# One more tile of each block in wide form: three of four natural tiles against a split vector

## The diff under test

Three of four natural tiles now take the wide form and one the narrow form. `n_high` and `n_low` work on 1536 elements of each partition instead of 1024, in two buffers as before, each larger; `e_hl` and `evec` are cut anew. In the repeated part, `t_wide` stands in the second half of a block rather than the first, but for the last block of a strip; `tS` has two buffers. The spill of `xin` is issued after the store of block 7 instead of block 10, and VectorE prepares its pieces two blocks sooner. In the last strip ScalarE makes two high parts at once ahead of the layer norm's work, and VectorE makes the low part behind its share of that. Memory is laid out anew for it. The diff, cut to its core:

```diff
@@ sync
             for s in range(NBLK):
                 J, i = divmod(s, NB)
                 sp.wait_ge(turned, 2 * s + 2)
                 sp.dma_start(scr[J, i], aT[:, s % SLOTS, :, :]).then_inc(stored[s % SLOTS], 16)
+                if s == NB - 3:
+                    sp.wait_ge(part_beta, NO)
+                    sp.dma_start(pscr, xin[:, :, :]).then_inc(part_out, 16)
                 if s + NAT < NBLK:
                     sp.wait_ge(nat_used, s + 1)
                     load_a(s + NAT)
-                if s == NB:
-                    sp.wait_ge(part_beta, NO)
-                    sp.dma_start(pscr, xin[:, :, :]).then_inc(part_out, 16)
@@ scalar
-                a.activation(n_hi[:, s % 2, :, :], nat[:, s % NAT, 2:4, :], ACT.Copy).then_inc(n_hi_ready, 1)
+                a.activation(n_hi[:, s % 2, :, :], nat[:, s % NAT, 1:TB, :], ACT.Copy).then_inc(n_hi_ready, 1)
...
             def t_copy(J):
                 act.wait_ge(nat_used, NB * J + NB)
                 if J:
                     act.wait_ge(t_row, J)
-                a.activation(tS[:, :], t_ps[:, :], ACT.Copy).then_inc(t_copied, 1)
+                else:
+                    act.wait_ge(consts, 14)
+                if J >= 2:
+                    act.wait_ge(strip_used, 20 * (J - 1))
+                a.activation(tS[:, J % 2, :], t_ps[:, :], ACT.Copy).then_inc(t_copied, 1)
...
+                if p % 2 == 0 and 2 * LAST + 2 <= p + 2 < NU_A and is_split(p + 2):
+                    hi_a(p + 2)
+                    hi_a(p + 3)
                 mid_act(u)
                 if p + 1 < 2 * LAST + 2 and is_split(p + 1):
                     hi_a(p + 1)
-                if 2 * LAST + 2 <= p + 2 < NU_A and is_split(p + 2):
-                    hi_a(p + 2)
@@ vector
-                v.tensor_tensor(n_lo[:, s % NAT, 2:4, :], nat[:, s % NAT, 2:4, :], f32(n_hi[:, s % 2, :, :]),
+                v.tensor_tensor(n_lo[:, s % NAT, 1:TB, :], nat[:, s % NAT, 1:TB, :], f32(n_hi[:, s % 2, :, :]),
                                 ALU.subtract).then_inc(n_lo_ready, 1)
...
             for s in range(NO - 2, LAG - 1):
                 n_low(s)
-                o = s - NO
+                o = s - NO + 2
...
+                mid_dve(u)
                 if 2 * LAST + 2 <= p + 2 < NU_A and is_split(p + 2):
                     lo_a(p + 2)
-                mid_dve(u)
@@ tensor
-                        if do_t and m < 2:
-                            mm(t_of[J % 2][:, k, :], tile, evec[:, 2 * i + m, :],
-                               start=i == 0 and k == 0 and m == 0, stop=False)
+                        if do_t and m == 0:
+                            mm(t_of[J % 2][:, k, :], tile, evec[:, i, :],
+                               start=i == 0 and k == 0, stop=False)
...
-                for c in range(2):
-                    mm(t_ps[:, :], e_hl[:, 2 * i + c, :], n_hi[:, s % 2, c, :], start=i == c == 0, stop=False)
-                    last = mm(t_ps[:, :], e_hl[:, 2 * i + c, :], n_lo[:, s % NAT, 2 + c, :], start=False,
-                              stop=i == NB - 1 and c == 1)
+                for c in range(3):
+                    mm(t_ps[:, :], e_hl[:, 3 * i + c, :], n_hi[:, s % 2, c, :], start=i == c == 0, stop=False)
+                    last = mm(t_ps[:, :], e_hl[:, 3 * i + c, :], n_lo[:, s % NAT, 1 + c, :], start=False,
+                              stop=i == NB - 1 and c == 2)
...
                 products_a(v - 2 * LAG)
-                if h == 0 and s <= NBLK:
+                if h == (0 if s % NB == 0 else 1) and s <= NBLK:
                     t_wide(s - 1)
```

More of the change, by code:

```diff
@@ L127, in sm @@
             top[0] += -(-n // 32) * 32
-            assert top[0] <= 6656
+            assert top[0] <= 5376
             return at(name, off, shape, dt)
@@ L155, in build @@
         rsb = sm("rsb", [P, 2, TB])
-        RING0 = 6656
+        RING0 = 5376
         VW0 = RING0 + SLOTS * 8192
-        NAT0 = VW0 + 15360
+        NAT0 = VW0 + 17920
         T0T0 = VW0 + 40960
@@ L164, in build @@
         NHI0 = HI0 + HA * 4096
-        TS0 = NHI0 + 8192
-        SP0 = TS0 + 2048
-        TF0 = SP0 + 1024
+        SP0 = HI0 + 8192
+        TF0 = NHI0 + 12288
         HEAD0 = RING0 + 11 * 8192
         ETMP0 = RING0 + 12 * 8192
-        assert HI0 + 24576 + arena_base <= SBUF_END
+        assert TF0 + 1024 + arena_base <= SBUF_END and HI0 + 24576 + arena_base <= SBUF_END
         aT = at("aT", RING0, [P, SLOTS, TB, RB])
@@ L180, in build @@
         vw = at("vw", VW0, [P, NT, 2 * P], F32R)
-        e_hl = at("e_hl", VW0, [P, NT // 2, P], F32R)
-        evec = at("evec", VW0 + 10240, [P, NT // 2, D])
-        e_tmp = at("e_tmp", ETMP0, [P, NT // 2, D])
+        e_hl = at("e_hl", VW0, [P, 3 * NB, P], F32R)
+        evec = at("evec", VW0 + 15360, [P, NB, D])
+        e_tmp = at("e_tmp", ETMP0, [P, 3 * NB, D])
         nat = at("nat", NAT0, [P, NAT, TB, RB])
         n_lo = at("n_lo", NAT0, [P, NAT, TB, RB], F32R)
-        n_hi = at("n_hi", NHI0, [P, 2, 2, RB], F32R)
-        tS = at("tS", TS0, [P, RB])
+        n_hi = at("n_hi", NHI0, [P, 2, 3, RB], F32R)
+        tS = at("tS", TT0, [P, 2, RB])
         tT = at("tT", TT0, [P, 2, TB, P], F32R)
@@ L394, in _ @@
             for o in range(NO):
-                mine = slice(4 * o, 4 * o + 4)
-                scaled = tmpw[:, :, :].rearrange("p (a b c) d -> p b a (c d)", b=2, c=2)
-                plain = h0[:, octet(o), :].rearrange("p (a b c) d -> p b a (c d)", b=2, c=2)
+                mine = slice(6 * o, 6 * o + 6)
+                scaled = tmpw[:, :, :].rearrange("p (a m) d -> p a m d", m=TB)
+                plain = h0[:, octet(o), :].rearrange("p (a m) d -> p a m d", m=TB)
                 pool.wait_ge(w_scaled, o + 1)
-                g.tensor_tensor(evec[:, mine, :].rearrange("p (a c) d -> p a (c d)", c=2), scaled[:, 0], plain[:, 0],
+                g.tensor_tensor(evec[:, 2 * o:2 * o + 2, :], scaled[:, :, 0, :], plain[:, :, 0, :],
                                 ALU.add).then_inc(e_ready, 1)
-                g.tensor_tensor(e_tmp[:, mine, :].rearrange("p (a c) d -> p a (c d)", c=2), scaled[:, 1], plain[:, 1],
-                                ALU.add).then_inc(e_ready, 1)
+                g.tensor_tensor(e_tmp[:, mine, :].rearrange("p (a c) d -> p a (c d)", c=3),
+                                scaled[:, :, 1:TB, :].rearrange("p a c d -> p a (c d)"),
+                                plain[:, :, 1:TB, :].rearrange("p a c d -> p a (c d)"), ALU.add).then_inc(e_ready, 1)
                 pool.wait_ge(e_hi, o + 1)
@@ L905, in t_rows @@
                 for k in range(TB):
-                    last = mm(t_of[J % 2][:, k, :], tS[:, k * P:(k + 1) * P], r_sum, start=False, stop=k == TB - 1)
+                    last = mm(t_of[J % 2][:, k, :], tS[:, J % 2, k * P:(k + 1) * P], r_sum, start=False, stop=k == TB - 1)
                 last.then_inc(t_row, 1)
```

## The program it belongs to

```python
h = relu(layernorm(x))                       # x: 5120 x 64
e = concat(p_u * (diag_u * h_u @ W_u) + h_u, p_i * (diag_i * h_i @ W_i) + h_i)
hh = adj @ (adj.T @ e)                       # adj: 5120 x 5120, float32; t = adj.T @ e
x = x + layernorm(hh) * gamma + beta + h
h = relu(layernorm(x))
T0 = h; T1 = adj @ T0; T2 = 2 * adj @ T1 - T0; T3 = 2 * adj @ T2 - T1
x = x + T0 @ w0 + T1 @ w1 + T2 @ w2 + T3 @ w3 + bias
```

## The kernel as it stood

| what | value |
|---|---|
| median of three runs | 1264.3 us |
| the profiled execution's own time | 1267.73 us |
| its span, on which all times of the trace are counted | 1265.9 us |
| busy share of the span: TensorE, its weight loads, VectorE, ScalarE | 96%, 80%, 76%, 74% |
| 200 to 500 us: TensorE, VectorE, ScalarE busy | 300.00, 209.28, 242.09 us |
| 200 to 500 us: DMA share, GB/s by stretches of 100 us | 0.95 to 0.96, 346 to 353 |
| 60 to 100 us: DMA share, GB/s by stretches of 10 or 15 us | 1.03 to 1.04, 413 to 419 |
| 60 to 135 us: TensorE's wait for the first copy into `hacc` | 10.2 us |
| 100 to 110 us: TensorE busy, granted clock | 2.99 us, 0.50 |
| one VectorE `n_lo`, `loA`, `hacc` add in 200 to 500 us | 1216, 1222, 692 ns |
| one ScalarE `hiB` copy, 128 x 2048 | 1910 ns |

### Its profile

The page is one execution under the profiler, slowest core; times in us unless marked ns, Lnnn a source line. Parts: engine busy times, 40 slices in busy tenths (PEclk is TensorE's granted clock), DMA queues, the critical chain, the costliest instruction groups (busy, mean ns, idle before and its releaser), DMA issues.

```text
span 1265.9 us, 18190 instructions
## 1 busy us (share of the span) xinstructions
PE 1209.8 (96%) x7193; PEld 1018.5 (80%) x7193; DVE 961.5 (76%) x806; ACT 930.6 (74%) x875; POOL 118.9 (9%) x120
## 2 busy tenths in 40 slices
PE   5996999999999999999988799999999999999998
PEld 4985889898888888888853577788888888887776
DVE  4344766767767766776677999999888888999997
ACT  3564887788788878887844778787766677777885
POOL 1220000000000000000001033322223200000000
PEclk7997999999999999999998799999999999999999
DMA  7697999999999999999865599999999899999995
GB/s 218 212 415 294 357 348 345 345 356 347 344 350 344 359 344 348 341 364 342 302 241 196 217 424 389 397 399 391 382 364 360 324 351 367 407 417 420 421 421 234
DMA packets 106183, 436.68 MB, mean 345 GB/s; under 512 B 14668, under 2 KB 14708, under 8 KB 66164
## 3 DMA queue, kind: packets, MB, share of 16 engines
q1 hardware_dynamic: 105360, 434.45, 90.1%
q0 software_dynamic: 384, 1.05, 0.2%
q10 hardware_dynamic: 356, 0.02, 0.0%
HBM read 328.01 MB, written 107.48 MB: 344 GB/s over the span
## 4 chain that ended last, share of the span: by engine, by line
PE 87%; DVE 8%; ACT 2%; DMA 2%; issue 2%; POOL 0%; SPq 0%; DVEq 0%; POOLq 0%; ACTq 0%
PE psT L885 14%; PE t_acc L887 11%; PE accs L1034 7%; PE accs L1036 7%; PE accs L1035 7%; PE acc L928 7%; PE acc L929 7%; PE accs L1031 7%; PE accs L1032 6%; DVE loB L797 5%; PE t_ps L898 4%; PE t_ps L899 4%; PE fin L1057 1%; DMA pscr<-xin 1%; PE t_acc L958 1%
## 5 line engine op out<-in xcount | busy, mean ns | idle before, releaser
L797 DVE TENSOR_TENSOR loB<-blkT,hiB 128x2048 fp32r<-128x2048 f32 x210 | 480.3, 2341 | 27.5 <-ACT hiB L608 27.2
L608 ACT ACTIVATE hiB<-blkT 128x2048 fp32r<-128x2048 f32 x210 | 391.5, 1910 | 23.6 <-PE accs L1036 20.7
L885 PE MATMUL psT<-ident,nat 128*128 128x128 f32 x1600 | 344.7, 278 | 0.7 <-DMA nat<-in_adj 0.6
L728 DVE TENSOR_TENSOR loA<-aT,hiA 128x1024 fp32r<-128x1024 f32 x188 | 229.6, 1222 | 93.6 <-ACT hiA L522 93.6
L514 ACT ACTIVATE aT<-psT 128x1024 f32<-128x1024 f32 x200 | 204.4, 1022 | 126.7 <-PE psT L885 126.4
L887 PEld LDWEIGHTS t_acc<-evec,nat 128*128 128x128 f32 x1600 | 238.1, 195 | 17.5 <-issue 0.2
L887 PE MATMUL t_acc<-evec,nat 128*128 128x64 f32 x1600 | 250.2, 251 | 0.0
L885 PEld LDWEIGHTS psT<-ident,nat 128*128 128x128 f32 x1600 | 234.3, 171 | 9.8 <-DMA nat<-in_adj 1.1
L1031 PE MATMUL accs<-hiB,vw 128*128 128x512 f32 x440 | 183.0, 416 | 16.3 <-DVE loB L797 13.6
L522 ACT ACTIVATE hiA<-aT 128x1024 fp32r<-128x1024 f32 x188 | 197.5, 1051 | 1.0 <-PE acc L929 1.0
L928 PE MATMUL acc<-hiA,tT 128*128 128x512 f32 x376 | 164.8, 438 | 12.4 <-DVE hacc L740 10.2
(11 more groups left out here) (118 smaller groups left out, 1085.9 us busy)
## 6 DMA issues: line engine op xcount, KB each, us to landing
blkT<-scr SPq DMA_DIRECT2D x210, 1024.0 KB, 7.2
nat<-in_adj SPq DMA_DIRECT2D x100, 1024.0 KB, 7.4
scr<-aT SPq DMA_DIRECT2D x100, 1024.0 KB, 7.2
xin<-in_x SPq DMA_DIRECT2D x5, 256.0 KB, 8.1
pscr<-xin SPq DMA_DIRECT2D x1, 1280.0 KB, 12.9
part<-pscr SPq DMA_DIRECT2D x1, 1280.0 KB, 5.4
result<-outacc POOLq DMA_DIRECT2D x8, 128.0 KB, 6.1
result<-outacc SPq DMA_DIRECT2D x2, 128.0 KB, 2.0
```

What stands on the lines that cost most here:

```text
L608: a.activation(hiB[:, (n + 1) % HB, :, :], blkT[:, slot, :, :], ACT.Copy).then_inc(b_hi, 1)
L728: v.tensor_tensor(loA[:, s % SLOTS, 2 * h:2 * h + 2, :], aT[:, s % SLOTS, 2 * h:2 * h + 2, :], f32(hiA[:, (splits(p) - 1) % HA, :, :]), AL ...
L797: v.tensor_tensor(loB[:, slot, :, :], blkT[:, slot, :, :], f32(hiB[:, (n + 1) % HB, :, :]), ALU.subtract).then_inc(b_lo, 1)
L885: turned_tile = tp(psT[:, 2 * (u % 2) + kk, m * P:(m + 1) * P], tile, ident[:, :])
```

## Forecast, written ahead of the run

The prediction took TensorE to bound the repeated part, with ScalarE nearly taking its place. It summed 1264.3 - 15 - 11 - 1 + 2 = 1239 us, 8 times in 10 between 1229 and 1252.

## Measured

The kernel now needs 2.3% less time.

The kernel takes 1235.43 us after the change, the median of four runs (1235.16 to 1236.92), against 1264.38 us before (1263.42 to 1266.66): a ratio of 0.9771, 95% interval 0.9754 to 0.9788, or 29 us less.

The account below looks back on a forecast made before the run.

Parts of the forecast that it names:

- Less work on TensorE: Repeated part: four narrow products go and two wide ones come per block, about 0.21 us less, 19 us over 89 blocks.
- ScalarE nearly becomes the bound: Repeated part: ScalarE's copies reach 5.6 us per block beside TensorE's 5.84 us, so 15 us of 19 were counted.
- The spill, counted at 11 us: At the start: issued three blocks sooner, it should end VectorE's 11.8 us wait before the first sum; 11 us gained.
- The waits for blocks: At the start, where DMA is full: some of the sooner spill's gain may turn into these; no separate size given.
- The longer `n_lo` at the start: Filling blocks: `n_lo` of about 1.8 us no longer fits behind turning of about 1.2 us; costs 2 us.
- The last strip, counted at 1 us: Last strip: its new order is worth perhaps 1 us.
- The way to a slower end: ScalarE waits for later `t_wide` before each `n_hi`, delaying TensorE's copies: 0.25 us more per block, about 1275 us; slower 0.06.

## Looking back

### Why the prediction was right

**The main cause.** The kernel became 29 us faster for two reasons above all. TensorE, which bounds the repeated part, has less to do there: with only two tiles of four in wide form and their products back in the first half of a block, the rest of the change kept, the kernel took 1253.15 us instead of 1235.43. And the spill of `xin` no longer holds the first sum: with the spill, and the preparing of it, put back in the old place the kernel took 1249.36 us. The last strip's order adds a third, smaller part: put back, 1240.36 us by the median, with 5.2 us more in its trace between the 89th and the 100th sum. The prediction was 1239 us, in a range of 1229 to 1252.

**Less work on TensorE, counted at 0.21 us per block: right, and a little small.** Ordinary blocks went from 5.94 us to 5.68 us, 0.26 us each. A wide product comes every 0.22 to 0.23 us, as counted. Turning half a block went down by more: from the last product of one half to the first of the next, 300.66 to 302.40 us before and 192.65 to 194.03 us after, so two narrow products fewer save 0.36 us, or 0.18 us each, where the prediction had 0.17. From the 2nd to the 89th sum 16.5 us were won; 15 had been predicted. That the two lie so close has luck in it: more was won in each ordinary block than counted, and more was lost at the ends of the strips, as the next two points show.

**ScalarE nearly becomes the bound: too dark for an ordinary block.** The prediction took 4 us off for this. The five copies were added up from their mean durations, to 5.6 us in a block. In the trace after they are 1.02, 1.05 and 1.49 us long, much as estimated, but ScalarE is busy for only 5.3 us of an ordinary block of 5.68 us (91.4 us in each 100), because a copy starts before the one ahead of it has ended: in one block `aT` runs from 188.63 us for 1.03 us, and the next copy starts at 189.56, 0.10 us early. The Trainium skill, ScalarE: Activation LUTs, What ACT_TABLE_LOAD costs, states that back-to-back activations overlap by about 93 ns; this trace agrees, with the 0.10 us just named. So in the ordinary blocks nothing was lost to a full ScalarE.

**Where the loss was instead: the ends of the strips.** The prediction took these blocks to gain like the others. In both kernels the sum that closes a strip and the two behind it take 18.72 us together (6.83 + 5.94 + 5.95 before, 7.67 + 5.10 + 5.95 after), so three blocks in ten gain nothing: 0.78 us at each of the eight strip ends between the 2nd and the 89th sum, some 6 us. Timeline of the kernel after at a strip's end, ScalarE, VectorE and TensorE:

```profile
205.81 0.60 ACT L499 ACTIVATE tS<-t_ps 128x512 f32<-128x512 f32 x1 [1.06 <-PE t_ps L904]
206.30 1.05 ACT L526 ACTIVATE hiA<-aT 128x1024 fp32r<-128x1024 f32 x1
...
207.38 1.23 DVE L733 TENSOR_TENSOR loA<-aT,hiA 128x1024 fp32r<-128x1024 f32 x1 [2.71 <-ACT hiA L526]
...
208.85 0.69 DVE L749 TENSOR_TENSOR hacc<-acc,hacc 128x512 f32<-128x512 f32 x1 [0.25 <-PE acc L934]
...
209.79 1.75 DVE L704 TENSOR_TENSOR n_lo<-nat,n_hi 128x1536 fp32r<-128x1536 f32 x1
...
211.46 2.51 DVE L733 TENSOR_TENSOR loA<-aT,hiA 128x1024 fp32r<-128x1024 f32 x2
...
212.73 0.50 PE L933 MATMUL acc<-hiA,tT 128*128 128x512 f32 x1 [0.32 <-DVE loA L733]
```

ScalarE stands 1.06 us for the last wide products before it may copy `tS`, the next high part comes late, VectorE stands 2.71 us for that, its `n_lo` and its low part follow late, and TensorE waits for the low part: the row shows 0.32 us of it, and over five strip ends from 200 to 500 us the waits of its weight loads and products for `loA` come to 2.7 and 1.5 us. In the block from 208.85 to 213.96 us ScalarE is busy without a break, 5.11 us, and VectorE for 5.03 us, so here the two helpers are full. That is read from the trace; no run took this wait away.

**The spill, counted at 11 us: right in kind; the size depends on what stands beside it.** The wait of 11.8 us is gone, and less of TensorE's work behind it ran at half clock: some 5.5 us before, from 107.0 us on, and 3.5 us after, from 92.0 to 95.5 us. By the second sum 11.3 us had been won in the traces, the late start of one execution included. With the spill put back 13.9 us were lost again. That number is larger since the wide products, half a block later, and a wait for GpSimd's `r_D` hold back a spill in the old place: it was issued at 102.87 us instead of 93.20. Beside the old wide form it is smaller: the sooner spill and the last strip's order alone won 10.9 us, of which about 6 us are left for the spill. The predicted 11 us lie between these two. The waits for blocks that the prediction feared did come, 0.7 us in the changed kernel.

**The longer `n_lo` at the start, counted at 2 us of loss: the wait is real, a loss is not shown.** TensorE waits 5.0 us for `n_lo` from 60 to 135 us. But with two wide tiles of four, and 0.2 us of such waits, it stands 2.9 us for a block that has not been loaded, and its first sum comes at 98.30 us, not before the 96.93 us of the changed kernel. Its lead of 2.8 us at the last filling block goes into that load, for which it waits 2.2 us more than the changed kernel, and, by an estimate, 1.7 us into a longer stretch at half clock in that execution.

**The last strip, counted at 1 us: mis-sized.** It measured 4.9 us by medians and 5.2 us in the traces. The prediction gave no working for its 1 us. What it left out is the waits of the layer norm's instructions on ScalarE: with the old order one of them was 2.24 us, and a high part stood behind it.

**The way to a slower end.** The prediction named ScalarE waiting for the later wide products, and 1275 us. It does wait, 0.4 us in an ordinary block, and TensorE feels it only at the ends of the strips. The opposite choice is the dangerous one: with the wide products left in the first half of each block the kernel took 1284.34 us, since TensorE then waits for `n_lo` in every block: its next product comes 0.69 us after the last one instead of 0.23 us.

### What to carry to other kernels

When work is moved from a full engine to helpers, look up when the helper's longer instruction may begin and when its result is first used: here the whole change gave 29 us with the wide products half a block later, and lost 20 us against the kernel before with that one line undone. Add up the occupancy of an engine from the starts of its instructions, not from their mean durations. Undo each part by itself before parts are credited: the sum of the three came to 36.5 us for a change of 29. A part's worth also depends on what stands beside it: the spill and the last strip's order were worth 10.9 us beside the old wide form and 18.8 us beside the new one.

### What the runs showed of the hardware

DMA was at a share of 0.95 to 0.96 at 346 to 353 GB/s in the repeated part before, which looks nearly full; after the change it moved 358 to 361 GB/s at 0.98 to 1.00, and from 60 to 100 us before it had moved 413 to 419 GB/s, loads and stores together, at 1.03 to 1.04. The time from issue to landing rose (median of the stores 7.2 to 11.0 us, of the block loads 7.4 to 9.1 us) and TensorE did not wait for it in the repeated part. So a share near 1 was not a limit here. That it tells of queued work instead is a reading of these numbers, which no run tested.

The granted clock fell to half, 1.2 GHz, in the trace after too, at 0.52 from 92.0 to 95.5 us, behind a stretch, from 75 to 90 us, in which TensorE had been busy for 12.09 of 15 us. In the kernel with the last strip's old order, whose program is the same up to there, TensorE had been busy for 12.52 of those 15 us, and the clock stayed at 1.00 from 92.0 to 95.5 us. From the 22nd to the 24th turned copy 7.73 us went by in the first and 6.31 us in the second. So these 1.4 us can differ between executions of the same instructions, and a difference of that size at this place is no effect of an edit.
